# Layer 0 attention of a fused four-layer network: rope partners on neighbouring partitions, and operand parts written in place by two half operations each

### What does this kernel compute?

```python
def rotate_half(t):                     # DH = 64
    t1, t2 = t[..., :DH // 2], t[..., DH // 2:]
    return concatenate([-t2, t1], axis=-1)
q = (x @ Wq).reshape(B, L, H, DH)       # H = 16
k = (x @ Wk).reshape(B, L, KV, DH)      # KV = 4
v = (x @ Wv).reshape(B, L, KV, DH)
q = q * cos + rotate_half(q) * sin
k = k * cos + rotate_half(k) * sin
attn = softmax(einsum('bqkgd,bskd->bkgqs', q.reshape(B, L, KV, G, DH), k) * DH ** -0.5)
x = layernorm(x + einsum('bkgqs,bskd->bqkgd', attn, v).reshape(B, L, H * DH) @ Wo)
```

### What does the change do?

The columns of the query and key weights are reordered on the chip (two VectorE copies at the start, after the loads), and so are the rows of cos and sin (eight loads instead of five), so that rope partners are neighbouring rows. The sin product is exchanged by two transfers, even and odd rows, instead of four. ScalarE casts each head's half straight into q_split, in two instructions of 64 partitions; GpSimd writes the remainders straight into q_split, in two instructions of 64 partitions, and waits for their end. Only q_max is still placed by transfers, two a unit instead of six. The tiles q_hi and q_rest are gone, and the fills of k_lo, earlier in the VectorE program before, now stand behind the wait for the loads.

```diff
--- before.py
+++ after.py
@@ -1858,6 +1858,8 @@
     with Stage(env, "l0a") as st:
         yT = st.sb("yT", [P, FULL])
         with Stage(env, "l0a_core") as sc:
+            wq_halves = sc.sb("wq_halves", [P, A_HEADS * A_DH])
+            wk_halves = sc.sb("wk_halves", [P, A_KV, P])
             wq = sc.sb("wq", [P, A_HEADS * A_DH])
             wk = sc.sb("wk", [P, A_KV, P])
             wv = sc.sb("wv", [P, A_KV * A_DH])
@@ -1867,8 +1869,6 @@
             v_st = [sc.sb(f"v_st{j}", [P, TPS, A_DH]) for j in range(A_KV)]
             q_f = [sc.sb(f"q_f{i}", [P, SEQ]) for i in range(2)]
             k_f = sc.sb("k_f", [P, SEQ])
-            q_hi = [sc.sb(f"q_hi{i}", [P, SEQ], F32R) for i in range(2)]
-            q_rest = [sc.sb(f"q_rest{i}", [P, SEQ], F32R) for i in range(2)]
             k_rest = sc.sb("k_rest", [P, SEQ], F32R)
             q_split = [sc.sb(f"q_split{i}", [P, 2, SEQ], F32R) for i in range(Q_SLOTS)]
             q_max = [sc.sb(f"q_max{i}", [P, 2, SEQ], F32R) for i in range(Q_SLOTS)]
@@ -1895,8 +1895,11 @@
             SHARED = len(shared)
             SUM_AT = 3
             PIECES = 4
-            loads = [(wq[:, :], dram["l0a_wq"]), (cos[:, :], dram["l0a_cos"]), (wk[:, :, :], dram["l0a_wk"])]
-            loads += [(sin[SWAP * i:SWAP * (i + 1), :], dram["l0a_sin"][SWAP * (i ^ 1):SWAP * (i ^ 1) + SWAP, :]) for i in range(P // SWAP)]
+            loads = [(wq_halves[:, :], dram["l0a_wq"]), (wk_halves[:, :, :], dram["l0a_wk"])]
+            for i in range(P // SWAP):
+                rows = slice(A_DH * (i // 2) + i % 2, A_DH * (i // 2 + 1), 2)
+                loads += [(cos[rows, :], dram["l0a_cos"][SWAP * i:SWAP * (i + 1), :]),
+                          (sin[rows, :], dram["l0a_sin"][SWAP * (i ^ 1):SWAP * (i ^ 1) + SWAP, :])]
             loads += [(wv[:, :], dram["l0a_wv"]), (wo[:, :, :], dram["l0a_wo"])]
             half = (slice(0, A_DH), slice(A_DH, P))
             rest = (half[1], half[0])
@@ -1929,6 +1932,11 @@
                 @block.vector
                 def _(dve):
                     nc.vector.memset(ones[:, :], 1.0)
+                    dve.wait_ge(loaded, 16 * len(loads))
+                    nc.vector.tensor_copy(wq[:, :].rearrange("p (h j two) -> p h j two", two=2, j=SWAP),
+                                          wq_halves[:, :].rearrange("p (h two j) -> p h j two", two=2, j=SWAP))
+                    nc.vector.tensor_copy(wk[:, :, :].rearrange("p k (h j two) -> p (k h) j two", two=2, j=SWAP),
+                                          wk_halves[:, :, :].rearrange("p k (h two j) -> p (k h) j two", two=2, j=SWAP))
                     for j in range(A_KV):
                         for h in range(2):
                             nc.vector.memset(k_lo[j][rest[h], h, :].bitcast(F32), 0.0).then_inc(is_set, 1)
@@ -2010,7 +2018,7 @@
                 elif what == "m":
                     h, qt = divmod(s, TPS)
                     if s == 0:
-                        pe.wait_ge(q_placed[p % Q_SLOTS], 96 * rounds((b, p)))
+                        wait_unit(pe, q_low, (b, p), 2, 2)
                         wait_keys(pe, k_high, (b, p), 1)
                     mm = nc.tensor.matmul(out[:, :], q_split[p % Q_SLOTS][:, h, qt * P:(qt + 1) * P], k_hi[kv][:, :],
                                           start=True, stop=True)
@@ -2052,11 +2060,11 @@
                 b, p = unit
                 pool.wait_ge(taken, count(use_of(listed, what, 0)) + SHARED)
                 if what == "q":
-                    wait_unit(pool, q_swapped, unit, 64, 64)
+                    wait_unit(pool, q_swapped, unit, 32, 32)
                 else:
-                    wait_keys(pool, k_swapped, unit, 64)
+                    wait_keys(pool, k_swapped, unit, 32)
                 if what == "q":
-                    wait_unit(pool, q_low, at(b, p, -2), 1, 1)
+                    wait_unit(pool, q_low, at(b, p, -2), 2, 2)
                     nc.gpsimd.tensor_tensor(q_f[p % 2][:, :], q_t[0][:, :], q_t[1][:, :], ALU.add).then_inc(q_added, 1)
                 else:
                     wait_keys(pool, k_low, at(b, p, -PAIRS_PER_KV), 1)
@@ -2066,31 +2074,26 @@
                 b, p = unit
                 wait_unit(act, q_added, unit, 1, 1)
                 wait_unit(act, e_ready, at(b, p, -Q_SLOTS), A_STEPS, A_STEPS)
-                wait_placed(act, at(b, p, -2))
-                nc.scalar.copy(q_hi[p % 2][:, :], q_f[p % 2][:, :]).then_inc(q_high, 1)
+                for h in range(2):
+                    nc.scalar.copy(q_split[p % Q_SLOTS][half[h], h, :], q_f[p % 2][half[h], :]).then_inc(q_high, 1)
 
             def pool_q_low(pool, unit):
                 b, p = unit
-                wait_unit(pool, q_high, unit, 1, 1)
-                wait_placed(pool, at(b, p, -2))
-                nc.gpsimd.tensor_tensor(q_rest[p % 2][:, :], q_f[p % 2][:, :], q_hi[p % 2][:, :], ALU.subtract).then_inc(q_low, 1)
-
-            def wait_placed(eng, unit):
-                if is_real(unit):
-                    eng.wait_ge(q_placed[unit[1] % Q_SLOTS], 96 * rounds(unit))
+                wait_unit(pool, q_added, unit, 1, 1)
+                if keyed(unit):
+                    wait_keys(pool, k_added, unit, 1)
+                wait_unit(pool, q_high, unit, 2, 2)
+                split = q_split[p % Q_SLOTS]
+                for h in range(2):
+                    nc.gpsimd.tensor_tensor(split[rest[h], h, :], q_f[p % 2][half[h], :], split[half[h], h, :], ALU.subtract).then_inc(q_low, 1)
+                wait_unit(pool, q_low, unit, 2, 2)
 
             def sp_place_high(sp, unit):
                 p = unit[1]
-                wait_unit(sp, q_high, unit, 1, 1)
+                wait_unit(sp, q_high, unit, 2, 2)
                 for h in range(2):
-                    for dst in (q_split, q_max):
-                        sp.dma_start(dst[p % Q_SLOTS][half[h], h, :].bitcast(F32), q_hi[p % 2][half[h], :].bitcast(F32)).then_inc(q_placed[p % Q_SLOTS], 16)
-
-            def sp_place_low(sp, unit):
-                p = unit[1]
-                wait_unit(sp, q_low, unit, 1, 1)
-                for h in range(2):
-                    sp.dma_start(q_split[p % Q_SLOTS][rest[h], h, :].bitcast(F32), q_rest[p % 2][half[h], :].bitcast(F32)).then_inc(q_placed[p % Q_SLOTS], 16)
+                    sp.dma_start(q_max[p % Q_SLOTS][half[h], h, :].bitcast(F32), q_split[p % Q_SLOTS][half[h], h, :].bitcast(F32)).then_inc(
+                        q_placed[p % Q_SLOTS], 16)
 
             def sp_place_keys(sp, unit):
                 kv = unit[1] // PAIRS_PER_KV
@@ -2116,6 +2119,7 @@
                 (kt, h), kv, slot = divmod(s, 2), p // PAIRS_PER_KV, p % Q_SLOTS
                 keys = slice(kt * P, (kt + 1) * P)
                 if s == 0:
+                    pe.wait_ge(q_placed[slot], 32 * rounds((b, p)))
                     pe.wait_ge(k_placed[kv], 32 * (b + 1))
                     pe.wait_ge(m_rows[slot], 32 * rounds((b, p)))
                 if s == SUM_AT + 1:
@@ -2269,15 +2273,14 @@
                 b, p = unit
                 sp.wait_ge(taken, count(use_of(listed, what, 0)) + SHARED)
                 _, swapped, turned = q_t if what == "q" else k_t
-                for i in range(P // SWAP):
-                    sp.dma_start(swapped[SWAP * i:SWAP * (i + 1), :], turned[SWAP * (i ^ 1):SWAP * (i ^ 1) + SWAP, :]).then_inc(
+                for i in range(2):
+                    sp.dma_start(swapped[i:P:2, :], turned[1 - i:P:2, :]).then_inc(
                         q_swapped if what == "q" else k_swapped, 16)
 
             def sp_unit(sp, b, p):
                 turn, rope, early = at(b, p, 1), at(b, p, 3), at(b, p, Q_SLOTS)
                 if is_real(rope):
                     sp_place_high(sp, rope)
-                    sp_place_low(sp, rope)
                     if keyed(rope):
                         sp_place_keys(sp, rope)
                 if is_real(turn):
@@ -2308,7 +2311,6 @@
                             sp_swap(sp, (0, p), listed, what)
                         if p < 3:
                             sp_place_high(sp, (0, p))
-                            sp_place_low(sp, (0, p))
                         if keyed((0, p)):
                             sp_place_keys(sp, (0, p))
                     sp_values(sp, (0, 0))
```

### What did one profiled run look like?

The page is one execution under the profiler, slowest core; times in us unless marked ns, Lnnn a source line. Parts: engine busy times, 40 slices in busy tenths (PEclk is TensorE's granted clock), DMA queues, the critical chain, the costliest instruction groups (busy, mean ns, idle before and its releaser), DMA issues. The chain is left out here.

```text
span 2278.1 us, 30505 instructions
## 1 busy us (share of the span) xinstructions
PE 1788.5 (79%) x9076; PEld 888.4 (39%) x9090; DVE 1653.8 (73%) x3703; ACT 986.0 (43%) x1947; POOL 764.2 (34%) x659
## 2 busy tenths in 40 slices
PE   3899999996556997569979837996656888739996
PEld 1444444442342335213344422325412333437775
DVE  2777777775656882489944866863568999779998
ACT  1334444442423662239841013661255666335552
POOL 2455555552030221300010131221015666434443
PEclk7899999997777997779988977997877998759998
DMA  4434344320004110321100032100010000020000
GB/s 128 96 93 94 87 97 95 92 70 21 8 22 129 44 38 2 123 88 37 37 3 0 1 122 69 44 23 5 17 39 18 0 0 0 13 81 1 0 0 19
DMA packets 98010, 105.64 MB, mean 46 GB/s; under 512 B 27650, under 2 KB 72196, under 8 KB 97252
## 3 DMA queue, kind: packets, MB, share of 16 engines
q1 hardware_dynamic: 97892, 104.18, 16.9%
HBM read 36.49 MB, written 19.92 MB: 25 GB/s over the span
## 5 line engine op out<-in xcount | busy, mean ns | idle before, releaser
L2214 ACT ACTIVATE l0a_core_probs<-bank 128x512 f32<-128x512 f32 x256 | 152.2, 598 | 193.1 <-PE bank L2128 186.5
L538 PE MATMUL bank<-stg_k_st,stg_q_st 48*128 48x512 bf16 (+3 forms) x768 | 171.8, 350 | 52.3 <-PEq L266 47.3
L2037 DVE TENSOR_REDUCE l0a_core_rowmax<-bank 128x1 f32<-128x512 f32 x256 | 169.2, 674 | 46.2 <-PE bank L2015 46.1
L1503 POOL TENSOR_TENSOR l3scan_hc<-l3scan_state,l3scan_c_sb 128x512 f32<-128x512 f32 x128 | 162.1, 1269 | 84.1 <-DVE l3scan_state L1485 77.9
L554 PE MATMUL bank<-stg_q_st,stg_k_st 64*128 64x512 bf16 (+3 forms) x768 | 166.0, 335 | 26.7 <-ACT l1a_core_probs L610 7.7
L1443 PE MATMUL bank<-l3scan_hc,ident 128*128 128x512 f32 x256 | 155.3, 698 | 29.5 <-DVE l3m_zs L1495 21.0
L591 DVE TENSOR_REDUCE l1f_core_rowmax<-bank 128x1 f32<-128x512 f32 x256 | 154.4, 671 | 10.3 <-PE bank L538 10.3
L2015 PE MATMUL bank<-l0a_core_k_hi,l0a_core_q_split 128*128 128x512 f32 x256 | 136.7, 543 | 29.8 <-DVE l0a_core_q_t L2034 17.1
L610 ACT ACTIVATE l1f_core_probs<-bank 128x512 f32<-128x512 f32 x256 | 138.0, 602 | 44.8 <-PE bank L554 41.5
L1485 DVE TENSOR_TENSOR_SCAN l3scan_state<-l3scan_decay,bank 128x512 f32<-128x512 f32 x128 | 154.1, 1209 | 1.5 <-ACT l3scan_decay L1465 1.5
L1765 POOL TENSOR_TENSOR l3e_hid_lo<-l3e_hid,l3e_hid_hi 128x512 fp32r<-128x512 f32 x72 | 100.8, 1400 | 136.3 <-DVE l3e_hid_hi L1756 136.3
(11 more groups left out here) (495 smaller groups left out, 4070.0 us busy)
## 6 DMA issues: line engine op xcount, KB each, us to landing
l0a_core_q_t<-l0a_core_q_t SPq DMA_DIRECT2D x128, 64.0 KB, 2.0
l0a_core_q_split<-l0a_core_q_hi SPq DMA_DIRECT2D x64, 128.0 KB, 2.3
l0a_core_q_max<-l0a_core_q_hi SPq DMA_DIRECT2D x64, 128.0 KB, 2.3
l0a_core_q_split<-l0a_core_q_rest SPq DMA_DIRECT2D x64, 128.0 KB, 2.4
l3g_w<-in_l3f_w SPq DMA_DIRECT2D x18, 256.0 KB, 5.6
l0a_core_k_t<-l0a_core_k_t SPq DMA_DIRECT2D x64, 64.0 KB, 2.0
l0a_core_k_lo<-l0a_core_k_rest SPq DMA_DIRECT2D x32, 128.0 KB, 2.3
stg_q_st<-l1a_q_scr SPq DMA_DIRECT2D x32, 96.0 KB, 2.5
```

Source lines behind the costliest of these rows:

```text
L538: nc.tensor.matmul(bank_of["m", n][:, 0:keys_to(qt)], q_st[g][half(r), j, qt * P:(qt + 1) * P], k_st[g][half(r), j, 0:keys_to(qt)], start= ...
L1503: nc.gpsimd.tensor_tensor(hc[n % HC_RING][:, :], state[n % RING][:, :], c_sb[n % RING][:, :], ALU.mult).then_inc(hc_done, 1)
L2037: ins = nc.vector.tensor_reduce(rowmax[p % 2][:, s:s + 1], src[:, :], AX.X, ALU.max)
L2214: nc.scalar.activation(probs[p % 2][:, kt, h, :], e_bank[(p + s + (s >= SUM_AT)) % 2][:, :], ACT.Exp, scale=scale).then_inc(exp_done, 1)
```

### How fast was the old version?

| what | measured |
|---|---|
| median of 3 runs | 2282.43 us (2281.42 to 2282.76) |
| the profiled execution's own time, and its span | 2279.79 us, 2278.1 us |
| attention stage | about 8.8 to 535 us of the span |
| in 400 to 500 us, busy | PE 93.32, DVE 71.98, ACT 40.71, POOL 58.36 us; granted TensorE clock 1.00 |
| last load of the stage landed, first value projection | 16.73 us |
| first rope projection (line 2007) | 26.49 us |
| swap issues q_t, placing issues q_hi to q_split, q_hi to q_max, q_rest to q_split | 128, 64, 64, 64 |

### Faster or slower?

Run time went up by 0.9%.

The changed kernel takes 2300.09 us (median of 5 runs, 2297.89 to 2308.28), the kernel before beside it 2281.42 us: a ratio of 1.009, interval 1.007 to 1.011, slower by 18.7 us. The profiled execution took 2304.87 us, with a span of 2303.1 us.

What follows compares the result with a forecast made beforehand. TensorE was taken to bound the attention stage (93 us busy of 100). Longer waits for the maxima, +14 us less 1 or 2 absorbed, and net -2 at the start summed to +10 us: 2292 us, between 2277 and 2300.

Steps and rivals of the forecast that it cites:

- the step from the stall to the time: Attention units with keys: 1.0 us more wait, fourteen times, is +14 us, of which later slack absorbs 1 or 2 us.
- the sum: Whole kernel: longer waits for the maxima and a net -2 us at the start give +10 us, 2292 us.
- The chain: Ahead of the sync queue: casts 0.62 to about 1.24 us, subtractions 1.29 to about 2.6; key remainder ends near 303.85, not 301.78.
- The rival, a half subtraction at half the price: GpSimd on 64 partitions costs half of 1.29 us; maxima go 0.3 us earlier, about 2276 us; chance of faster 0.2.
- The stall: TensorE's wait for row maxima before a unit's first score product, 14 times, 17.6 us in all, grows by 1.0 us each.
- Fewer transfers: Sync queue in the units: four issues shorter, but the chain it waits for is longer; units without keys gain nothing.
- The start: Fills and weight copies after the loads: first projection about 3.7 us later, against 5 to 6 us saved; net -2.
- the fill of the pipeline: After the first projection: two-issue swaps, fewer placing issues and no placed remainder save about 5 to 6 us.

### Why was the prediction right in its direction and too small in its size?

The main cause is shown: the sync queue sends a unit's row maxima only after it has waited for the key remainder, and TensorE's first score product waits for the maxima. The change ends that remainder about 2 us later, because each cast and each subtraction of the query became two instructions that take as long each as the one did; the maxima go out 1.0 us later. The forecast was 10 us over the kernel before, 2292 us; measured are 18.7 us over it, 2300.1 us. With the maxima moved ahead of the key remainders in the queue the changed kernel took 2273.6 us and the kernel before 2270.7 us, a difference of 3 us where it had been 18.7 us. With the half operations alone the kernel took 2305.5 us, with the neighbouring rows alone 2279.6 us, beside 2283.5 us for the kernel before.

- **What failed is the step from the stall to the time**: the sum left TensorE's clock at its full level, as it stood in every row of the stage before, and so put its fall at nothing. After a stall of about 2.0 us the granted clock fell to 1.2 GHz in 3 of 14 units, at 1.55 us each: 4.7 us, a third on top of the 12.8 us that came with the longer stall. With the stall made 1.4 us longer still, to 3.3 or 3.4 us, it fell in 13 of 14 units, and the kernel took 2340.3 us; with the maxima moved ahead in the changed kernel, and the stall gone, it never fell between the first and the last score product. With these 4.7 us, and with nothing absorbed, the stage is 12.8 + 4.7 - 2.1 = 15.4 us longer, which is what the landmarks of the two profiled executions show; the sum had 10.
- **The chain was priced rightly.** It was said that an operation costs by its columns, so that two casts take 1.24 us and two subtractions 2.6 us instead of 0.62 and 1.29; measured 1.26 and 2.64 us, at 616 and 1278 ns for one on 64 partitions. The Trainium skill, "GPSIMD Engine Reference", section "2.1 Instruction dispatch", says that all eight cores get every instruction and each works on its own 16 partitions; the trace agrees for the subtraction, 1278 ns on 64 partitions beside 1285 ns on 128. The rival, a half subtraction at half the price, is out.
- **The stall was nearly right.** It was said to grow by 1.0 us, as the maxima are issued that much later; from their copy to their issue it is 7.08 us instead of 6.08 us. The wait before the first score product went from about 1.15 us to about 1.95 us, by 0.7 us in the mean of the 14, and the unit intervals with an undisturbed clock grew by 0.92 us: 12.8 us over 14, where the forecast had 14 us less 1 or 2. Where the 0.2 us between stall and interval lie is not shown. The Trainium skill, "DMA: Bandwidth & Descriptors", section "Anatomy of one DMA — SWDGE (gpsimd) path", says that the engines that move data wait on no semaphore and that the wait stands on the issuing sequencer; the trace agrees on this queue, the sync engine's, which issued nothing for 3.0 us before the key remainder was ready, with the maxima ready behind it.
- **Fewer transfers gained nothing in the units.** It was said that the shorter queue would wait for the longer chain. Four placing issues and two swap issues less a unit freed the queue, which then stood idle for the remainder for 43.7 us in 15 waits and had not waited for it at all before; the DMA share between 100 and 500 us fell from 0.39 to 0.20, and the time did not follow.
- **The start came out as said, one term of it by another part.** The fills and weight copies behind the loads made the first rope projection 4.05 us later (3.7 us forecast), the fill of the pipeline behind it gave back 6.1 us (5 to 6 forecast), 2.1 us earlier in all. The forecast gave the 5 to 6 us to the two-issue swaps and to the placing transfers saved. The runs give them to the swaps: the fill took 41.9 us before, 36.0 us with the neighbouring rows alone, and 43.0 us with the half operations alone. The first projection itself came at 26.5 to 28.2 us in three executions with the start unchanged, so 1 or 2 us of the start are within its scatter.
- **The last 3 us are not in this stage.** The stages that the change does not touch took 1717 to 1728 us in the eight profiled executions of this study, by no order that follows the change, and in the main they were longer where TensorE had stood longer at 1.2 GHz in them: 522 of 1717 us in the kernel before, 527 of 1718 us with the neighbouring rows alone, 539 of 1727 us in the changed kernel, 547 of 1728 us with the key remainder moved ahead. At half the clock 17 us more are worth about 8 us by estimate, of the 9.6 us by which the changed kernel's profiled execution was longer there. Whole executions of one kernel differ in the same way: with the neighbouring rows alone they went from 2275.5 us at a mean granted clock of 0.876 to 2290.5 us at 0.868. Why the clock stood low for longer there is open, and so is how much of the 3 us of the medians is the change's.

The time of 2300.09 us lies just outside the range, 2277 to 2300 us, whose upper end had no room for the 4.7 us of the clock in the stage and the 3 us outside it.

### What carries over to other kernels?

Before counting transfers saved, look which wait holds the queue that issues them: here six issues a unit less were worth nothing in the units, since urgent 2 KB transfers stood behind a wait for a slow chain. Moving them ahead was worth about 28 us in the changed kernel (from 18.7 us above the kernel before to 9.9 us below it) and 13 us in the kernel before (2283.5 to 2270.7 us). Splitting these operations by partitions, to write the results where they are wanted, doubled their time; price them by columns, and follow them to what waits for the last part. When a stall of TensorE grows, add what the granted clock does after it: the same stage's rows at both levels give the price, and a run with the stall made longer tells how often it is paid.

### What did the runs show of the hardware?

- The granted clock after a stall of TensorE in this stage: after the 13 stalls of 1.0 to 1.7 us in the kernel before, taken at the full clock, it never fell, nor after one of 2.29 us. After stalls of 1.9 to 2.2 us it fell in 3 of 14 units, in the changed kernel and again with the half operations alone, only one of them in the same unit; it also fell after the one stall of 1.96 us with the neighbouring rows alone, and after one of 2.05 us, before the very first score product, in the kernel before with its maxima moved ahead. After stalls of 3.3 to 3.4 us it fell in 13 of 14. In these units each fall costs 1.4 to 1.6 us.
- A cast by ScalarE of 512 columns took 616 ns on 64 partitions and 621 ns on 128, a subtraction by GpSimd 1278 and 1285 ns.
- Swap transfers between even and odd partitions, 64 rows of 2 KB, took 2.0 us to landing, as the transfers of 32 neighbouring rows did; the strided rows cost nothing that the rows show.
